# Output add, store and score banks cut finer in the last stage of a fused attention and FFN layer

## What was changed

The two adds of a tile are made for each quarter (32 tokens), after every second sub, in place of two halves at the end of the tile. VectorE's wait for the tile's residual, which comes before its first add, so moves from after the eighth sub to after the second. Each quarter is stored by its own transfer of 512 KB: SyncE's queue has quarters 0 and 2, GpSimd's has 1 and 3, so each has two stores per tile in place of one. The scores have three PSUM banks in place of two.

```diff
+                if sub % 2 == 1:
+                    nv += 2
+                    vmark_q[(tt, sub // 2)] = nv
...
         def od_mark(tt):
-            return 16 * (tt // 3 + 1)
+            return 32 * (tt // 3 + 1)
...
-            s_ps = [... for i in range(2)]
+            s_ps = [... for i in range(3)]
...
+                def emit_out(tt, qq):
+                    sy.wait_ge(VEC.h, vmark_q[(tt, qq)])
                     sy.dma_start(
-                        out=out_d[tt * P: tt * P + 64, :]
+                        out=out_d[tt * P + qq * 32: tt * P + (qq + 1) * 32, :]
...
                 for tt in range(NT):
-                    emit_out(tt)
+                    emit_out(tt, 0)
+                    emit_out(tt, 2)
...
                 def emit_out1(ttE):
-                    g.wait_ge(VEC.h, vmark_tile[ttE])
-                    g.dma_start(
-                        out=out_d[ttE * P + 64:(ttE + 1) * P, :]
+                    for qq in (1, 3):
+                        g.wait_ge(VEC.h, vmark_q[(ttE, qq)])
+                        g.dma_start(
+                            out=out_d[ttE * P + qq * 32: ttE * P + (qq + 1) * 32, :]
...
-                            if gidx >= 2:
-                                pc, pg = divmod(gidx - 2, 8)
+                            if gidx >= 3:
+                                pc, pg = divmod(gidx - 3, 8)
                                 t.wait_ge(SCA.h, sca_exp(pc, pg))
...
-                    for hf in range(2):
-                        lo, hi = hf * 2048, (hf + 1) * 2048
-                        if hf == 0:
-                            v.wait_ge(XS[tt % 3].h, xs_mark(tt))
+                        if sub % 2 == 1:
+                            qq = sub // 2
+                            lo, hi = qq * 1024, (qq + 1) * 1024
+                            if qq == 0:
+                                v.wait_ge(XS[tt % 3].h, xs_mark(tt))
                         ... the same two adds over [lo:hi]
```

More of the change, by code:

```diff
@@ L661, in build @@
         vmark_mult = {}
-        vmark_half0 = {}
+        vmark_q = {}
         vmark_tile = {}
@@ L668, in build @@
                 vmark_mult[tt * 8 + sub] = nv
-            nv += 2
-            vmark_half0[tt] = nv
-            nv += 2
+                if sub % 2 == 1:
+                    nv += 2
+                    vmark_q[(tt, sub // 2)] = nv
             vmark_tile[tt] = nv
@@ L695, in build @@
             rdb = p5ctx.enter_context(nc.sbuf_tensor("rdb", [P, 32], F32, side="right"))
-            s_ps = [p5ctx.enter_context(nc.psum_tensor(f"s_ps{i}", [P, 512], F32)) for i in range(2)]
+            s_ps = [p5ctx.enter_context(nc.psum_tensor(f"s_ps{i}", [P, 512], F32)) for i in range(3)]
             a_ps = [p5ctx.enter_context(nc.psum_tensor(f"a_ps{i}", [P, 512], F32)) for i in range(2)]
@@ L713, in _ @@
                     sy.wait_ge(SQ.h, tap_xnT_sq)
-                def emit_out(tt):
-                    sy.wait_ge(VEC.h, vmark_half0[tt])
+                def emit_out(tt, qq):
+                    sy.wait_ge(VEC.h, vmark_q[(tt, qq)])
                     sy.dma_start(
-                        out=out_d[tt * P: tt * P + 64, :]
+                        out=out_d[tt * P + qq * 32: tt * P + (qq + 1) * 32, :]
                         .rearrange("t (d h) -> d t h", h=32),
-                        in_=xasm[tt % 3][:, 0:2048]
+                        in_=xasm[tt % 3][:, qq * 1024:(qq + 1) * 1024]
                         .rearrange("d (t h) -> d t h", h=32)).then_inc(OD[tt % 3].h, 16)
@@ L729, in emit_out1 @@
                 def emit_out1(ttE):
-                    g.wait_ge(VEC.h, vmark_tile[ttE])
-                    g.dma_start(
-                        out=out_d[ttE * P + 64:(ttE + 1) * P, :]
[L733 to L736, removed]
+                    for qq in (1, 3):
+                        g.wait_ge(VEC.h, vmark_q[(ttE, qq)])
+                        g.dma_start(
+                            out=out_d[ttE * P + qq * 32: ttE * P + (qq + 1) * 32, :]
+                            .rearrange("t (d h) -> d t h", h=32),
+                            in_=xasm[ttE % 3][:, qq * 1024:(qq + 1) * 1024]
+                            .rearrange("d (t h) -> d t h", h=32)).then_inc(OG[ttE % 3].h, 16)
+                        OG[ttE % 3].n += 16
                 if taps:
@@ L772, in _ @@
                                 mm = t.matmul(
-                                    s_ps[gidx % 2][:, k4 * P:(k4 + 1) * P],
+                                    s_ps[gidx % 3][:, k4 * P:(k4 + 1) * P],
                                     kst[cki % 2][:, ts * P:(ts + 1) * P],
@@ L817, in _ @@
                             s.activation(ebf[cki % 2][:, g * 512:(g + 1) * 512],
-                                         s_ps[gidx % 2][:], AF.Exp).then_inc(SCA.h, 1)
+                                         s_ps[gidx % 3][:], AF.Exp).then_inc(SCA.h, 1)
                             SCA.n += 1
@@ L842, in _ @@
                         assert VEC.n == vmark_mult[vs]
-                    for hf in range(2):
-                        lo, hi = hf * 2048, (hf + 1) * 2048
-                        if hf == 0:
-                            v.wait_ge(XS[tt % 3].h, xs_mark(tt))
[L847 to L860, removed]
+                        if sub % 2 == 1:
[3 more added lines that the diff above has]
+                                v.wait_ge(XS[tt % 3].h, xs_mark(tt))
+                            v.wait_ge(VEC.h, VEC.n)
+                            v.tensor_tensor(xasm[tt % 3][:, lo:hi],
+                                            xasm[tt % 3][:, lo:hi],
+                                            tmpa_full[:, lo:hi], ALU.add)\
+                                .then_inc(VEC.h, 1)
+                            VEC.n += 1
+                            v.wait_ge(VEC.h, VEC.n)
+                            v.tensor_tensor(xasm[tt % 3][:, lo:hi],
+                                            xasm[tt % 3][:, lo:hi],
+                                            ffno[:, tt * 4096 + lo: tt * 4096 + hi],
+                                            ALU.add).then_inc(VEC.h, 1)
+                            VEC.n += 1
+                            assert VEC.n == vmark_q[(tt, qq)]
             @block.sync
```

## The program it belongs to

```python
xn = _layernorm(x, axis=-1)                     # x: (2, 4096, 4096) f32
q = einsum('bse,edh->bsdh', xn, Wq) + bq        # D = 128, 32 heads
k = einsum('bse,edh->bsdh', xn, Wk) + bk        # 8 heads, repeated 4 times
v = einsum('bse,edh->bsdh', xn, Wv) + bv
scores = einsum('bsdh,bseh->bsde', q, k) / sqrt(128)
attn = softmax(scores, axis=-1)                 # 128 x 128 for every token
out = einsum('bsde,bseh->bsdh', attn, v).reshape(x.shape)
ffn = xn @ weight.T + bias + lora(xn)
return x + out + ffn
```

## Where the time went without the edit

| what | us |
|---|---|
| time, median of 3 runs | 1674.72 (1673.79 to 1887.15) |
| the profiled execution, its own time | 1673.22 |
| its span, slowest core (core 2) | 1671.3 |
| start of the last stage in it | about 1331 |
| DVE busy, whole span | 260.5 |
| ACT busy, whole span | 499.1 |
| PE busy, whole span | 1389.9 |
| POOL busy, whole span | 264.9 |

### Profiler output for the unedited kernel

How to read it: one execution, slowest core, us unless ns; L and a number is a source line. 1 busy time by engine, 2 the same in 40 slices (tenths; PEclk the granted TensorE clock), 3 DMA queues, 4 the chain that set the end, 5 groups by cost and what they waited for, 6 DMA issues and landing times.

```text
span 1671.3 us, 20232 instructions; the slowest of 8 cores (1656.1 to 1671.3 us)
## 1 busy us (share of the span) xinstructions
PE 1389.9 (83%) x8705; PEld 690.4 (41%) x8705; DVE 260.5 (16%) x260; ACT 499.1 (30%) x496; POOL 264.9 (16%) x135
## 2 busy tenths in 40 slices
PE   1227899999999999999969999999999877677630
PEld 0113344444444444444434444444444355555520
DVE  6893200000000000000000000000000044434332
ACT  2553011100110023333333333333333355555420
POOL 6441011111111111111001111101111221111111
PEclk9999999999999999999959999999999955555555
DMA  9420977777777777777756767777777787777877
GB/s 223 144 87 6 90 76 76 76 76 76 76 76 76 76 76 76 77 76 78 73 101 69 69 69 72 75 76 76 76 76 70 88 109 106 112 103 106 116 106 101
DMA packets 440470, 144.76 MB, mean 87 GB/s; under 512 B 433136, under 2 KB 433168, under 8 KB 439312
## 3 DMA queue, kind: packets, MB, share of 16 engines
q0 software_dynamic: 340032, 109.92, 62.1%
q1 hardware_dynamic: 83456, 29.36, 8.1%
q10 hardware_dynamic: 16896, 4.20, 2.4%
HBM read 207.20 MB, written 20.97 MB: 137 GB/s over the span
## 4 chain that ended last, share of the span: by engine, by line
PE 69%; issue 13%; DMA 8%; DVE 5%; POOL 3%; ACT 2%; POOLq 0%; ACTq 0%; DVEq 0%; SPq 0%
PE qk_ps L426 39%; PE f_ps L610 27%; DMA out<-xasm 3%; DMA out<-xasm_e 2%; DVE lnst L227 1%; DMA qkscr<-tsb 1%; POOL xasm L747 1%; DMA wsl<-wall 1%; DVE lnst L216 1%; PE f_ps L615 1%; DVE lnst L212 1%; PE xa_ps L441 1%; PE s_ps L772 1%; POOL xasm_e L747 1%; DMA xt<-x_in 1%
## 5 line engine op out<-in xcount | busy, mean ns | idle before, releaser
L426 PE MATMUL qk_ps<-xnT,wsl 128*128 128x512 bf16 x3072 | 667.7, 381 | 6.5 <-DMA wsl<-wall 5.5
L426 PEld LDWEIGHTS qk_ps<-xnT,wsl 128*128 128x128 bf16 x3072 | 301.4, 98 | 372.2 <-issue 12.9
L610 PE MATMUL f_ps<-xnT,wsl 128*128 128x512 bf16 x2048 | 449.3, 380 | 1.1 <-ACT tsb L550 1.1
L610 PEld LDWEIGHTS f_ps<-xnT,wsl 128*128 128x128 bf16 x2048 | 198.2, 98 | 249.9 <-issue 16.7
L642 ACT ACTIVATE ffno<-f_ps,fb_sb 128x512 f16<-128x512 f32 x64 | 152.4, 2629 | 299.0 <-PE f_ps L615 299.0
L831 DVE RECIPROCAL rdb<-b_ps 128x16 f32<-128x16 f32 x64 | 16.2, 252 | 1262.1 <-PE b_ps L792 1262.1
L772 PE MATMUL s_ps<-qst,kst 8*128 8x128 bf16 x1024 | 136.9, 298 | 78.2 <-DMA kst<-qkscr 40.1
L817 ACT ACTIVATE ebf<-s_ps 128x512 bf16<-128x512 f32 x256 | 140.8, 595 | 137.1 <-PE s_ps L772 136.2
L379 POOL DMA_DIRECT2D wsl<-wall x46 | 77.2, 1679 | 591.0 <-PE qk_ps L426 577.7
L465 ACT ACTIVATE qsks<-qk_ps,bqss 128x512 bf16<-128x512 f32 x16 | 36.8, 2536 | 373.2 <-PE qk_ps L426 373.2
L772 PEld LDWEIGHTS s_ps<-qst,kst 8*128 8x128 bf16 x1024 | 90.6, 125 | 117.6 <-issue 105.4
(11 more groups left out here) (70 smaller groups left out, 464.1 us busy)
## 6 DMA issues: line engine op xcount, KB each, us to landing
wsl<-wall POOLq DMA_DIRECT2D x80, 1024.0 KB, 10.0
xt<-x_in SPq DMA_DIRECT2D x8, 2048.0 KB, 10.6
xasm<-x_in POOLq DMA_DIRECT2D x10, 1024.0 KB, 13.4
xasm_e<-x_in POOLq DMA_DIRECT2D x6, 1024.0 KB, 14.5
out<-xasm SPq DMA_DIRECT2D x5, 1024.0 KB, 16.8
out<-xasm POOLq DMA_DIRECT2D x5, 1024.0 KB, 15.8
qkscr<-tsb SPq DMA_DIRECT2D x16, 256.0 KB, 2.7
out<-xasm_e SPq DMA_DIRECT2D x3, 1024.0 KB, 15.6
```

Of the source, the lines that this page charges most:

```text
L426: mm = t.matmul(qk_ps[bank + half][:], wsl[ft % 2][:, c * P:(c + 1) * P], xnT[:, c * TPC + half * 512: c * TPC + (half + 1) * 512], start= ...
L610: t.matmul(f_ps[bank + half][:], wsl[ft % 2][:, c * P:(c + 1) * P], xnT[:, c * TPC + half * 512: c * TPC + (half + 1) * 512], start=(c == ...
```

## On the chip

The edit saved 3.5% of the run time.

The changed kernel takes 1615.08 us (median) against 1673.45 us: a ratio of 0.9654, 95% interval 0.9629 to 0.9679, so 58 us less. In some executions of either kernel the cores of one die run at a lower granted clock and take longer; the medians count those executions, the ratios leave them out. Nearly all of the gain is in the last stage. From GpSimd's first load there (the row whose wait ended with `ffno`) to the end of the span, the mean of the eight cores went from 333.7 to 276.8 us, while the start of the stage moved only from 1329.9 to 1328.9 us.

A forecast was written before the change was run, and what follows sets the result against it. The prediction took GpSimd's queue of large transfers to bound the last stage, and summed 1675 + 0 + 0 + 5 = 1680 us, between 1662 and 1698, with 0.84 for within 2%.

The forecast's parts named there:

- What bounds the stage: Last stage: bound by GpSimd's queue of 22 transfers of 1 MB, one every 12 to 19 us; VectorE waits for residuals.
- The step that failed: GpSimd's queue, last stage: same bytes in 8 more issues, between 0 and 22 us, taken as plus 5 us.
- splitting the store is no gain: GpSimd's queue: the 15.2 us landing wait before the next load becomes two halves of about 7.6 us, no gain.
- The way to a faster time that it named: GpSimd's queue: smaller stores overlap issue with landing, halving waits ahead of five reloads; some 35 us less, about 1640 us.
- Third bank as 0: Scores, last stage: removes up to 33.7 us of PE waiting on the exponential, but GpSimd's chain is no shorter: 0.
- The earlier wait for the residual as 0: Last tile: last quarter ready near 1656, before GpSimd's last store at 1658.55; costs 0, with a small margin.
- Quarter adds as 0: VectorE, last stage: 9.2 us of work spread into gaps, but GpSimd's chain is no shorter: 0.

## Looking back

### Why the prediction was wrong

**The main cause.** GpSimd's queue of large transfers is what the last stage waits for, and with every transfer at 1 MB the next one was issued only when the one before had landed. Each such hand-over left the queue without a packet for 4 to 9 us (core 3). With the store cut in two, its first 512 KB are queued behind a load that still moves. That edit alone took the kernel from 1673.56 to 1626.91 us; with everything else of the change and the store whole it took 1664.8 us. When the split store was made to wait for the loads ahead of it, the kernel took 1660.03 us. The hand-over can be read from two rows of core 3 of the kernel before, the landing of the load issued at 1469.08 and the next store:

```profile
xasm<-x_in POOLq DMA_DIRECT2D x1, 1024.0 KB, 17.0
...
1486.38 2.76 POOL L731 DMA_DIRECT2D out<-xasm  x1 [14.55 <-issue]
```

The load landed 17.0 us after its issue, at 1486.07, and the store was issued 0.31 us after that. It is the same in every hand-over of the stage on all eight cores: 128 came 0.31 us after the landing of the transfer ahead, and the 40 with a written wait for a landing 0.66 to 0.67 us after it. The releaser that the profile names there, "issue" or an instruction of VectorE, is not what ended the wait.

The gap can be seen in the packets. The three lines below are of core 3 of the kernel before, a stretch of 4 us around the hand-over from a load to the 1 MB store issued at 1486.38: the engines' busy tenths in 40 slices, the GB/s of each slice, and the packets of GpSimd's queue (q0).

```profile
DMA  0021225645566678764323210010100000002955
GB/s 18 18 82 46 61 67 115 133 97 118 102 90 87 72 51 49 51 36 21 23 20 21 15 5 5 5 8 3 8 3 0 0 0 0 0 0 41 205 82 82
...
q0 software_dynamic: 10, 0.04, 6.4%
```

And the same of the changed kernel, 1460 to 1464 us, where the load issued at 1450.23 gives way to the store issued at 1452.99, while the second piece, issued at 1463.82, is only being added:

```profile
DMA  9999695868956999379919987929959939759749
...
q0 software_dynamic: 193, 0.71, 92.2%
```

Before, GpSimd's queue moved 0.04 MB in these 4 us, all of it in the last four slices, and for a while no queue moved anything; after, it moved 0.71 MB. Added up from the packet records of core 3, from the stage's first load on, all stretches without a packet of GpSimd's queue:

```
kernel                          first to last packet   without a packet   stretches over 1 us
before                                327.6 us             124.4 us           21
changed                               276.5                 84.5              15
before + GpSimd's store split         278.6                 92.3              15
the same, held back                   323.7                114.1              19
changed, GpSimd's store whole         320.0                114.4              21
```

The changed kernel has 51.1 us less from first to last packet, and 39.9 of them are such stretches. With GpSimd's store split alone they are 32.1 of 49.0 us, and holding that store back brings 45.1 us back, 21.8 of them as such stretches (over the eight cores 31.4 of 48.5 and 17.5 of 37.5). So the empty stretches are a large part of the gain, not all of it. In the rest of the time the queue has packets and moves the same bytes faster: 186.3 us with the split store against 203.2 before and 209.6 with it held back; why is open. That the gain comes from queueing the store behind the moving load does not hang on this: it was gone, but for 9 and 13 us, in the two kernels that lack just that, at 1664.8 and 1660.03 us.

**What bounds the stage: right for the kernel before.** The prediction took GpSimd's transfers as what ends last, and computation as waiting for them. Before, VectorE waited 15.7 and 12.9 us for the residual of tiles 6 and 7 on core 3; after, 19.0 and 17.8 us. (The issues were 11.7 to 21.1 us apart on core 2, not 12 to 19.) It is a near thing: with GpSimd's store split alone VectorE waited for no residual on core 3, and the last stores waited for its adds.

**The step that failed.** The prediction said that GpSimd's bytes stay the same in 8 more issues, so plus 5 us, and that splitting the store is no gain, since GpSimd's issues follow one another at the same pace without a written wait for a landing. That pace was taken for the speed of the transfers. It contained the hand-over: even without a written wait each 1 MB issue waited for the landing of the one ahead, and some 3.4 us more passed until its first packets. The term was not plus 5 but minus 47 us (1673.56 to 1626.91 us with the store split alone). The sign that was there to read is idle time named "issue" ahead of every 1 MB transfer, 9 to 16 us on an engine whose own part is 2.76 us, next to a DMA share of 0.78 in a stage said to be bound by transfers.

By the Trainium skill ("DMA: Bandwidth & Descriptors", section "Anatomy of one DMA — SWDGE (gpsimd) path") a GpSimd transfer has a fixed cost of about 2.0 us; an estimate from that figure makes 8 more of them some 16 us dearer. The runs here disagree with that estimate: the 8 more came with a stage 48 us shorter. The same page's rule to batch transfers to 1 MiB or more for at least 75% of peak (section "Measured (HBM→SBUF, 128 partitions, SWDGE, issued from GpSimd)") is stated from loads and does not lead to the faster kernel here: the kernel with 512 KB loads was 33 us faster than the one with 1 MB loads, and that with 512 KB stores 47 us faster.

**The way to a faster time that it named: the right direction, 25 us short, with the wrong mechanism.** It gave 1640 us for the case that the reload waits only for the landing of a smaller store, and a chance of 0.08 to any gain over 2%. From the last store's issue to the reload it did get shorter, 15.2 to 20.6 us before and 9.2 to 11.2 after (core 3). But the two pieces together take longer than the whole did, 19.7 to 21.6 us from the first piece's issue to the reload; the gain is that the first starts 2.7 us after the second load and not 12.7 to 17.3. With the same small stores and that overlap taken away by a wait, 33 of 47 us were gone.

**Third bank as 0: nearly right.** By itself it gave a ratio of 0.9933, 12 us, although it took nearly all of the waiting on the exponential away. Splitting SyncE's store alone gave as much (0.9938), and all but GpSimd's split together no more (0.9954). Where these 12 us come from was not settled by a run. They lie mostly between a tile's two loads: in tiles 3 to 7 these were 16.2 us apart before and 14.4 with either of these two edits (eight cores). The gains of the edits do not add up. The packet records narrow it down. In the kernel before, 32 of 176 GpSimd transfers (eight cores) had their first packets more than 4.5 us after the issue, up to 7.3, in place of about 3.4. In 31 of these SyncE had issued a 1 MB store between 3.2 us before and 1.4 us after, and no transfer with such a store that near started on time. Beyond 3.4 us each, the 22 starts of a core add up to 14.4 us before and to 1.6 with the third bank alone, where none was late; with SyncE's store split alone 8.3 us were left, and with all but GpSimd's split 2.7. VectorE's adds come at the same moments as SyncE's stores, so which of the two delays the start was not isolated.

**The earlier wait for the residual as 0: right, with a wrong size.** The prediction had the last tile done 27 us after its residual landed. It took 16.3 us (1577.28 to 1593.6), since ScalarE had done the exponentials of the next two chunks by 1571, during the wait, and the quarters then followed at 4.6 us each in place of 7 to 8.

**Quarter adds as 0: wrong once the queue is faster.** From the last load's issue to the end took 53.5 us before, 51.0 with GpSimd's store split alone and 44.2 with the full change (eight cores). In the kernel with the split alone the last tile's stores waited for adds made at the tile's end (issued at 1606.00 on core 3, right after an add that began at 1603.13). In the changed kernel the adds were done at 1593.6 and the last store, issued at 1600.48, waited for the queue instead. So of the 8.4 us by which the stage is shorter with the full change than with the split alone, 6.8 are in the tail. That the quarter adds bring them is read from these rows; no run took them away alone, and the third bank and SyncE's smaller stores came with them.

### What to carry to other kernels

Where idle time named "issue" stands ahead of each large transfer of GpSimd, several times its own issue time, compare the issue with the landing of the transfer ahead. If the one follows the other at once each time (here 0.3 us), the next transfer is held until the last has landed, though no wait is written. Then cut one side of each hand-over (here to 512 KB) so that the next piece is queued while the last still moves, and judge by the DMA share of the stage and the gaps of that queue, not by bytes and issues. Once the queue is faster, cut the work that feeds its last transfers as fine as the transfers.

### What the runs showed of the hardware

- Transfers issued by GpSimd, of 128-byte runs between memory and 128 partitions: 1 MB behind 1 MB was issued 0.3 us after the landing of the one ahead, or 0.7 us where the kernel waits for a landing itself, in all 168 cases of the kernel before (eight cores, 8.8 to 19.2 us of idle time each). 512 KB behind a moving 1 MB, and 1 MB behind a moving 512 KB, came at once, 2.7 and 1.7 us after it.
- In no run and on no core were more than 1.5 MB of these transfers issued and not landed. That is not the whole rule: of four loads of 512 KB three went out back to back in 5.04 us, and in tiles 3 to 7 the fourth was held 11 to 15 us, until 0.35 us after the third had landed, in all 40 cases, though the first had landed 9 to 12 us before. What decides was not measured.
- GpSimd's own part of an issue is not all fixed: 2.76 us for 1 MB, 1.69 us for 512 KB.
- From the issue of a 1 MB transfer into an empty queue to its first packets 3.3 to 3.5 us pass in most cases of the kernel before, and up to 7.3 in the 32 of 176 that were late, 31 of them with a 1 MB store of SyncE issued within 3.2 us before or 1.4 us after. The store issued at 1486.38 has its first full slices at about 1489.6.
